# Two streams of output tiles interleaved tile by tile in an attention layer

**Profile.** How to read it: one execution, slowest core, us unless ns; L and a number is a source line. 1 busy time by engine, 2 the same in 40 slices (tenths; PEclk the granted TensorE clock), 3 DMA queues, 4 the chain that set the end, 5 groups by cost and what they waited for, 6 DMA issues and landing times.

```text
span 2431.4 us, 40159 instructions; the slowest of 8 cores (2387.9 to 2431.4 us)
## 1 busy us (share of the span) xinstructions
PE 2336.5 (96%) x12746; PEld 1134.7 (47%) x12746; DVE 1303.0 (54%) x2675; ACT 750.6 (31%) x1337; POOL 706.6 (29%) x740
## 2 busy tenths in 40 slices
PE   5999999999999999999999999999799999999998
PEld 2445555444444455544444455553344445554443
DVE  5225877555532567655543276764444337765443
ACT  3145554224300455412210155532120025552000
POOL 0100000011112777411110577711111157761110
PEclk9999999999999999999999999999999999999999
DMA  8998776877742555669893455568997436566551
GB/s 201 197 221 189 163 174 155 200 209 222 170 100 51 93 88 90 152 175 229 175 193 61 65 97 92 105 131 206 188 194 153 74 63 94 93 122 143 152 151 70
DMA packets 208828, 346.71 MB, mean 143 GB/s; under 512 B 116464, under 2 KB 116464, under 8 KB 200432
## 3 DMA queue, kind: packets, MB, share of 16 engines
q0 software_dynamic: 70144, 201.36, 42.6%
q1 hardware_dynamic: 119040, 109.08, 17.9%
q10 hardware_dynamic: 19440, 33.69, 5.3%
HBM read 411.17 MB, written 41.94 MB: 186 GB/s over the span
## 4 chain that ended last, share of the span: by engine, by line
PE 85%; DMA 11%; DVE 2%; issue 1%; ACT 1%; ACTq 0%; DVEq 0%; POOL 0%; SPq 0%; POOLq 0%
PE pj L1316 45%; PE pj L1367 24%; PE pj L1333 9%; DMA y<-xys 5%; DMA xys<-x 2%; DMA big<-otok 2%; PE pa L1412 1%; PE px L1405 1%; DMA ring<-w_v 1%; PE px L1424 1%; PE po L1443 1%; PE po L1440 1%; DMA xln<-x 1%; PE pj L1470 1%; DVE bst L926 1%
## 5 line engine op out<-in xcount | busy, mean ns | idle before, releaser
L1316 PE MATMUL pj<-ring,big 128*128 128x512 bf16 x6144 | 1355.9, 383 | 47.5 <-DVE to L1190 22.6
L1316 PEld LDWEIGHTS pj<-ring,big 128*128 128x128 f16 (+1 forms) x6144 | 602.1, 99 | 779.2 <-issue 81.1
L1367 PE MATMUL pj<-big,ring 128*128 128x512 f16 x2688 | 608.6, 379 | 9.1 <-ACT xys L712 5.1
L1367 PEld LDWEIGHTS pj<-big,ring 128*128 128x128 bf16 x2688 | 253.9, 98 | 292.9 <-issue 13.9
L958 DVE TENSOR_TENSOR big<-pj,brow 128x512 bf16<-128x512 f32 x128 | 88.5, 691 | 302.5 <-PE pj L1316 302.5
L712 ACT COPY xys<-pj 128x512 f32<-128x512 f32 x144 | 84.1, 584 | 479.5 <-PE pj L1367 479.5
L1333 PE MATMUL pj<-big,ring 128*128 128x512 f16 x1024 | 230.9, 379 | 0.0
L628 POOL DMA_DIRECT2D y<-xys x128 | 73.4, 574 | 445.4 <-DVE xys L1198 420.7
L583 POOL DMA_DIRECT2D ring<-w_qk x192 | 104.0, 559 | 325.6 <-PE pj L1316 201.4
L1018 DVE SCALAR_TENSOR_TENSOR xys<-pj,lnr,xys 128x512 f32<-128x512 f32 x144 | 107.7, 748 | 147.2 <-ACT xys L712 112.9
L1176 DVE SCALAR_TENSOR_TENSOR tf<-pj,r,c_b 128x512 f32<-128x512 f32 x128 | 95.2, 747 | 167.8 <-PE pj L1316 144.9
(11 more groups left out here) (117 smaller groups left out, 2066.8 us busy)
## 6 DMA issues: line engine op xcount, KB each, us to landing
ring<-w_qk POOLq DMA_DIRECT2D x192, 256.0 KB, 6.1
ring<-w_v POOLq DMA_DIRECT2D x64, 512.0 KB, 12.5
stg<-w_f SPq DMA_DIRECT2D x32, 1024.0 KB, 7.9
ring<-wscf POOLq DMA_DIRECT2D x64, 512.0 KB, 7.8
ring<-w_o POOLq DMA_DIRECT2D x64, 512.0 KB, 10.9
xys<-x ACTq DMA_DIRECT2D x128, 256.0 KB, 5.0
y<-xys POOLq DMA_DIRECT2D x128, 256.0 KB, 7.0
xln<-x SPq DMA_DIRECT2D x28, 1024.0 KB, 9.5
```

Source lines behind the costliest of these rows:

```text
L1316: last = tensor.matmul(bank[:, :], src(k, m), ring[c % 3][:, k * 512:(k + 1) * 512], start=(k == 0), stop=(k == NT - 1))
L1367: last = tensor.matmul(bank[:, :], ring[c % 3][:, w0:w0 + 128], rhs, start=(k == 0 and slot in (P1, P2, P5)), stop=(k == 7), skip_group_ch ...
```

**Timings so far.**

| what | before |
|---|---|
| time, median of three runs | 2429.7 us (lowest 2422.57) |
| the profiled execution: its own time | 2432.99 us |
| its span on the slowest core (core 5) | 2431.4 us |
| shortest and longest span of a core | 2387.9 us (core 0), 2431.4 us (core 5) |
| mean granted TensorE clock, core 0 and core 5 | 0.995 and 0.988 |
| TensorE, matmuls busy | 2336.5 us (96%) |
| VectorE busy | 1303.0 us (54%) |
| ScalarE busy | 750.6 us (31%) |
| GpSimd busy | 706.6 us (29%) |
| the chain that ended last: TensorE, DMA | 85%, 11% of the span |
| matmuls of V, f and o tiles (L1316) | 1355.9 us busy, 47.5 us idle before them named in the group |

**Computes.**

```python
xn = layernorm(x)                              # x: 8 x 4096 x 2048, f32
q, k, v = xn @ Wq + bq, xn @ Wk + bk, xn @ Wv + bv   # 16 heads of 128
qf, kf = elu(q) + 1, elu(k) + 1                # chunks of 128 tokens
kv_ex = exclusive cumsum over chunks of kf^T v
A = where(causal, qf kf^T, 0)                  # inside a chunk
out = (qf kv_ex + A v) / (qf ksum_ex + A.sum + 1e-6)
s = out @ Wo + bo                              # the "o" tiles
Wt = clip(round(W / mean(|W|)), -1, 1)
g = silu(layernorm(xn) @ Wt)                   # the "f" tiles
y = x + s * g
```

**Patch.** The order of the 64 tiles of f and o becomes a list: f0 to f7 of the first chunk and o0 to o3, then one f tile and one o tile in turn, the o tile four tiles behind, and four o tiles at the end. What is bound to that order follows it: the weight chunk that a tile reads, the step at which the ring's next chunk is requested (after the last tile of the chunk that it displaces), and the steps at which the residual is loaded (`xr_step`). The left over attention takes three half groups for each unit in place of four. `ln_apply`, the second half of LayerNorm, runs two steps after `ln_stats` in place of one, and the transposes of its result one step later.

```diff
@@ -79,10 +79,36 @@
         for p in range(NP)]
 
 
+def fo_order():
+
+    turn = [(0, m, False) for m in range(8)] + [(0, m, True) for m in range(4)]
+    for j in range(24):
+        turn += [(1 + j // 8, j % 8, False), ((4 + j) // 8, (4 + j) % 8, True)]
+    return turn + [(3, m, True) for m in range(4, 8)]
+
+
+FO_TURN = fo_order()
+FO_STEP = {nmo: FO0 + at for at, nmo in enumerate(FO_TURN)}
+FO_LAST = {FO_STEP[n, 7, o]: 2 * n + o for n in range(4) for o in (False, True)}
+
+
 def of_fo(i):
 
-    n, m = divmod(i - FO0, 16)
-    return n, m % 8, m >= 8
+    return FO_TURN[i - FO0]
+
+
+def xr_step(k):
+
+    at = FO_STEP[k // 8, k % 8, True]
+    if k < 4:
+        return FO0 + k
+    was = FO_STEP[(k - 4) // 8, (k - 4) % 8, True]
+    return min(max(at - 4, was + 4), at - 1)
+
+
+XR_AT = {}
+for _k in range(32):
+    XR_AT.setdefault(xr_step(_k), []).append(_k)
 
 
 NQ = 16
@@ -137,7 +163,7 @@
         return mm_group(p, QK0 + n * 8 + 7)
     if kind == "quad":
         return mm_product(p, n, P3)
-    return mm_group(p, FO0 + n * 8 + 7)
+    return mm_group(p, FO_STEP[n // 2, 7, n % 2 == 1])
 
 
 N_CHUNKS = chunk_base(NP)
@@ -214,11 +240,11 @@
     return None, None, head(hh - 1, 1)
 
 
-TAIL = {1: (27, 28, None), 3: (None, None, 28),
-        5: (28, 29, None), 7: (None, None, 29),
-        9: (29, 30, None), 11: (None, None, 30),
-        13: (30, 31, None), 15: (None, None, 31),
-        17: (31, None, None)}
+TAIL = {1: (27, 28, None), 2: (None, None, 28),
+        4: (28, 29, None), 5: (None, None, 29),
+        7: (29, 30, None), 8: (None, None, 30),
+        10: (30, 31, None), 11: (None, None, 31),
+        13: (31, None, None)}
 
 
 def tail_units(i, end):
@@ -562,8 +588,8 @@
                     n, m, o = of_fo(i)
                     if i in X_AT[p]:
                         load_x(X_AT[p][i])
-                    if i - 2 in LN_AT[p] and p > 0:
-                        transpose_x(LN_AT[p][i - 2])
+                    if i - 3 in LN_AT[p] and p > 0:
+                        transpose_x(LN_AT[p][i - 3])
                     if o and m == 7:
                         if n < 2:
                             load_bias(p, 6 + n)
@@ -644,14 +670,14 @@
                                     weight_sums(p, qd + 1)
                                 load_chunk(c0 + 4 + qd + 3)
                         continue
-                    if i < FO0 or p == 0:
-                        c = c0 + (i + 1) // 8 + 2
-                    else:
-                        c = c0 + 4 + NQ + (i + 1 - FO0) // 8 + 2
-                    if i % 8 == 7 and c < N_CHUNKS:
-                        load_chunk(c)
+                    if i < FO0 and i % 8 == 7:
+                        load_chunk(c0 + i // 8 + 3)
                         if p > 0 and i == QK0 - 9:
                             weight_sums(p, 0)
+                    if i in FO_LAST:
+                        c = chunk_base(p + 1) - 8 + FO_LAST[i] + 3
+                        if c < N_CHUNKS:
+                            load_chunk(c)
                     k = p * NG + i - 1
                     if k > FO0 and (k % NG == NG - 1 or i - 1 >= FO0):
                         n, m, o = of_fo(k % NG)
@@ -896,13 +922,10 @@
                         ternary(i)
                     if i in LN_AT[p]:
                         ln_rs(LN_AT[p][i])
-                    if i - 3 in LN_AT[p] and p == 0:
-                        copy_x(LN_AT[p][i - 3])
-                    if i >= FO0:
-                        if not o and m < 4:
-                            load_xr(p, n, m)
-                        if o and 2 <= m < 6:
-                            load_xr(p, n, m + 2)
+                    if i - 4 in LN_AT[p] and p == 0:
+                        copy_x(LN_AT[p][i - 4])
+                    for k in XR_AT.get(i, ()):
+                        load_xr(p, k // 8, k % 8)
 
         @block.vector
         def _(vector):
@@ -1164,7 +1187,7 @@
 
             def evict_f(p, n, m):
                 j = (p * 4 + n) * 8 + m
-                i = FO0 + n * 16 + m
+                i = FO_STEP[n, m, False]
                 vector.wait_ge(s_mm, mm_group(p, i))
                 if j >= 2:
                     vector.wait_ge(s_silu, j - 1)
@@ -1180,7 +1203,7 @@
 
             def evict_o(p, n, m):
                 j = (p * 4 + n) * 8 + m
-                i = FO0 + n * 16 + 8 + m
+                i = FO_STEP[n, m, True]
                 k = p * 8 + 4 + n
                 vector.wait_ge(s_mm, mm_group(p, i))
                 if m == 0:
@@ -1257,8 +1280,8 @@
                             ternary(TERN_AT[t])
                     if i in LN_AT[p]:
                         ln_stats(LN_AT[p][i])
-                    if i - 1 in LN_AT[p]:
-                        ln_apply(LN_AT[p][i - 1])
+                    if i - 2 in LN_AT[p]:
+                        ln_apply(LN_AT[p][i - 2])
 
         @block.tensor
         def _(tensor):
@@ -1285,12 +1308,9 @@
                         tensor.wait_ge(s_vev, p * 32 + n + 1)
                     elif n < FO0:
                         tensor.wait_ge(s_evq, p * 64 + n - QK0 + 1)
-                    elif (n - FO0) % 16 < 8:
-                        tensor.wait_ge(
-                            s_fev, p * 32 + (n - FO0) // 16 * 8 + n % 8 + 1)
                     else:
-                        tensor.wait_ge(
-                            s_oev, p * 32 + (n - FO0) // 16 * 8 + n % 8 + 1)
+                        n, m, o = of_fo(n)
+                        tensor.wait_ge(s_oev if o else s_fev, p * 32 + n * 8 + m + 1)
                 return bank_of(*what)
 
             def wait_chunk(c, j):
@@ -1311,7 +1331,7 @@
                 for k in range(NT):
                     if p == 0 and i + 1 < MT and k == (8 if i == 0 else 4):
                         transpose_x(i + 1)
-                    if i % 8 == 0 and k % 4 == 0:
+                    if m == 0 and k % 4 == 0:
                         wait_chunk(c, k // 4)
                     last = tensor.matmul(
                         bank[:, :], src(k, m), ring[c % 3][:, k * 512:(k + 1) * 512],
@@ -1512,10 +1532,11 @@
                             for qd in range(NQ):
                                 quad(p, qd)
                         continue
-                    if p == 0 or i < QK0:
+                    if i < FO0:
                         c = chunk_base(p) + i // 8
                     else:
-                        c = chunk_base(p) + 4 + NQ + (i - FO0) // 8
+                        n, m, o = of_fo(i)
+                        c = chunk_base(p + 1) - 8 + 2 * n + o
                     if i < MT:
                         if p == 0:
                             tensor.wait_ge(s_xc, i + 1)
@@ -1527,28 +1548,26 @@
                     if i == QK0 + 4:
                         tensor.wait_ge(s_vev, (p + 1) * 32)
 
-                    if i == FO0 + 8:
+                    if i == FO_STEP[0, 0, True]:
                         tensor.wait_ge(s_ot[0], 16 * 8 * (p + 1))
                         tensor.wait_ge(s_ot[2], 16 * 8 * (p + 1))
-                    if i == FO0 + 12:
+                    if i == FO_STEP[0, 4, True]:
                         tensor.wait_ge(s_ot[1], 16 * 8 * (p + 1))
                         tensor.wait_ge(s_ot[3], 16 * 8 * (p + 1))
                     if i < QK0:
                         rows(p, i, c, xtile, i % 8)
                     elif i < FO0:
                         columns(p, t // 4, t % 4, c)
-                    elif of_fo(i)[2]:
-                        rows(p, i, c, otile, i % 8)
                     else:
-                        rows(p, i, c, xtile, i % 8)
+                        rows(p, i, c, otile if o else xtile, m)
                     if p == 0 and 0 <= t <= LAST_SLOT:
                         attention(p, t)
                     if p > 0 and i >= FO0:
                         tail(p, i, 1)
                     if p == 0:
                         ternary(t)
-                        if i - 3 in LN_AT[p]:
-                            transpose_x(LN_AT[p][i - 3])
+                        if i - 4 in LN_AT[p]:
+                            transpose_x(LN_AT[p][i - 4])
 
     return nc
```

**Predicted.** TensorE was taken as the limit in the f and o stages; 42.6 us of waits plus 16.5 of clock gave at most 59, two thirds counted: 2429.7 - 40, about 2390, stated as 2388 us, range 2370 to 2416.

**Outcome.** New time over old: 1.0092, so slower.

The changed kernel is slower: its time over that of the kernel before is 1.0092, 95% interval 1.0051 to 1.0133 (medians of 17 runs each: 2469.58 and 2439.39 us). The ratio leaves out runs in which a whole die was granted a lower clock; the medians do not. Over the runs of that ratio the mean of the eight cores was 2422.6 us, against 2411 to 2412 us for the kernel before (in the runs beside the experiments): about half of the loss is a slower mean core, the other half a wider spread between cores.

A forecast was written before the change was run, and what follows sets the result against it.

The forecast's parts named there:

- The first half: In f and o stages, TensorE waits on VectorE's o and f evictions (22.6 and 6.8 us) because of the residual.
- the window: Time between two uses of a residual buffer in the f and o stages: eight tiles, about 28 us, after the change.
- counted the bytes: In the f and o stages, matmuls, bytes and evictions were to stay the same.
- The prediction's clock term: Lower granted clock in two f and o stages, going with idle time: some 7.5 and 9 us of matmul time.
- two thirds of 59 us: Share of the f and o stages' 42.6 + 16.5 us counted as coming back: about 40 us.
- The wait for transposed attention outputs: In f and o stages, TensorE waits 13.2 us for transposes into big; left over attention would end about two tiles earlier.
- The slower case that the prediction named: At f and o weight chunks, TensorE waits about 3 us for each of 28: near 2470 us; slower by over 2%: 0.04.

**Why the prediction was wrong.**

**The cause of the outcome.** The changed kernel is 0.9% slower because the new order of f and o tiles, with the steps for chunk requests and residual loads that are bound to it, meets the DMAs that transpose the next phase's normalised x: the y stores and residual loads land later, VectorE stands for the residual, and TensorE stands for VectorE. With the order alone put back, and the other two parts of the change kept, the ratio to the kernel before was 1.0003 (0.9953 to 1.0053), an interval that just touches the changed kernel's (1.0051 to 1.0133). With the transposes replaced by plain copies of the same bytes, the changed kernel took 0.9915 of the kernel before, and the kernel before with the same replacement 0.9923: no difference is left on the slowest core. The loss lies in the two phases whose f and o stages hold these transposes: from the first f eviction of one phase to that of the next, the mean of the cores went from 580.5 to 589.9 us and from 584.2 to 587.1 us. The phase before them became 1.6 us shorter, and the last stage 2.8 us.

**Where the mechanism was right.** The prediction held that TensorE waits because VectorE stands before the residual, and that spreading the o tiles removes this. The first half is what the chain of waits shows on the slowest core of the changed kernel too: a y store of 31.0 us, a residual load of 30.7 us into the same buffer, VectorE's addition, an f eviction, TensorE.

**The step that failed.** The prediction gave each residual buffer eight tiles, about 28 us, in place of four, and held this against the store's 7.0 us (the load's is 5.0) as if such times were constants. They are medians of a whole run, and the change itself moved them in the two stages with transposes. There a store's mean landing went from 8.6 and 8.8 us to 12.2 and 11.9 us, and the longest of a core, in the mean of the cores, from about 20 to about 32; on the slowest core one store and its load took 62 us, more than twice the window. In these stages store and load together took over 28 us in 75 of 448 uses of a buffer, 14 before. VectorE's wait for the residual rose from 66.8 to 110.1 us in the mean of the cores, all of it there (49.9 to 96.3 us), where the forecast needed it to fall. Some 57 of the 96.3 us came with sums over 28 us; that the window failed below them as well was not followed up.

**Why the landings grew.** The prediction counted the bytes and found them the same; it left out when they move. In the old order eight f tiles in a row bring no new store; in the new one there is a store and a residual load every second tile. Worked out from the traces, while a transpose was under way a y store was in flight for 10.0 of its 15.5 us before and for 20.4 of its 21.4 us after; a weight chunk was in flight during 121 and 128 of 128 transposes. With the stores and loads cut to an eighth of their bytes, or with the chunks cut to an eighth, the transposes took 11.2 and 11.4 us and TensorE had at most 1.2 us of gaps in these stages. So it takes the stream of stores and residual loads, the chunks and the transposes together. That the missing pauses are how the new order brings them together is argued and not shown: transfers that take longer overlap more whatever slows them, and an order with the same pauses and the changed steps for chunk requests and residual loads was not tried.

**The sum.** Nearly all of the loss is TensorE standing still. In the second phase, 9.4 us longer, its gaps grew from 14.5 to 22.9 us and its matmul time from 566.0 to 567.0 us; in the third, 2.9 us longer, the gaps grew by 2.6 us (means of the cores). The granted clock of the second phase's f and o stage fell from 0.984 to 0.963, but most of the half-speed time that was added (the clock records show full or half speed) lay in gaps: it cost the matmuls there 3.7 us, some 3 before. The prediction's clock term, 16.5 us to be won back on the slowest core, had the right kind (idle time and a lower granted clock come together) and the wrong sign, and it was too large: it took the whole low clock as matmul time, where by the records about 12 us fell on matmuls and the rest on gaps that the sum already held.

**The gain that never was.** The two thirds of 59 us that were to come back would not have come without transposes either. With plain copies in both, the changed order was 0.9915 and the old one 0.9923 of the kernel before (in the mean of the cores some 4.5 us apart), and VectorE's wait for the residual 57.7 and 49.8 us. A window twice as long did not shorten that wait; what did was less traffic (22.0 us in the mean of the cores with the bytes of stores and residual loads cut to an eighth, 15.4 with the chunks').

**The other terms.** The wait for transposed attention outputs, 13.2 us on the slowest core, did go, as predicted. It bought 2.8 us in the last stage (223.3 to 220.5 us) and nothing in the whole: with only the closer attention and the later LayerNorm the kernel took as long as before, and on its slowest core TensorE waited 53.6 us for VectorE (29.4 before). The slower case that the prediction named, TensorE waiting some 3 us for each f and o chunk, to near 2470 us, came near in time (the median is 2469.6 us) by luck, since its cause did not occur: TensorE waited 2.7 us for weights in all on the slowest core, and those were V's. It was right that the DMA engines were heavily loaded and wrong about who would wait for them: VectorE for the residual, and not TensorE for weights.

**Rivals that fell.** That a store waits behind the chunk requested before it on GpSimd's queue: the stores moved to ScalarE's queue landed no sooner (median 8.8 us, 8.6 on GpSimd's queue) and the ratio was 1.0187; with plain copies for the transposes, and the chunks still on the stores' queue, the mean store of these stages fell from 12.2 and 11.9 to 9.1 and 9.2 us. That the transposes, issued a step later, now meet the chunks: with the LayerNorm part put back the ratio was 1.0192. Left untested is whether the transposing itself or its small packets does the harm, since the plain copies changed both.

**What a transposing DMA costs.** In the changed order 512 KB of x took a median of 20.8 us transposed and 10.8 us copied plainly (core 2, the second f and o stage). The Trainium skill's page "Advanced Engine Details and Errata", section "X-Bar Transpose (TRN2)", says that transposing DMAs are as fast as regular ones; here, under load, the measurement decides otherwise. The 256-byte packets on SyncE's queue, 18944 in a stage with those of the attention outputs, took 31 ns each before and 47 ns after (means over eight cores and two stages), with 24 ns when stores and residual loads were cut and 35 ns when the chunks were. The Trainium skill's page "DMA: Bandwidth & Descriptors", section "Queues, rings and completion order", says that each DMA engine takes turns between the queues it has work for, a packet at a time. Packets that take longer when other queues carry more fit that, but no run here shows the turns.

**What to carry to other kernels.**

Before spreading a burst of transfers evenly, look at what its pauses were good for: if another transfer runs in them (here one that transposes, in many small packets), the same bytes without pauses can take longer. Read the landing times of the stage that the change acts in, with their tails, and not the medians of the whole run; a buffer's window is to be held against store plus load under the worst load in that stage. Here a transfer had no fixed price in stages whose DMA engines were 0.85 busy before the change: the store's mean there rose by 3 to 4 us with the same bytes. When a stage's time is taken between two events, check that the change does not move one of the events.

**What the runs showed of the hardware that was not expected.**

The same 14 MB on SyncE's queue took 43 us of all DMA engines as plain copies and loads, 64 us with transposes in the old order and 84 us in the new one (means of the eight cores over stages two and three). More DMA busy time moved about the same bytes: in the second f and o stage the engines were busy for 238 us in the changed kernel, 203 us before and 184 us with plain copies in the changed order, and they moved 191, 195 and 204 GB/s (means of the cores), so a busy DMA engine here is not one at its peak. And the disturbance needs all three streams: with the chunks cut to an eighth, stores of full size land in a mean of 4.7 us where all three streams at full size gave 12.2; with stores and residual loads cut to an eighth, the transposes land in 11.2 us where they took 21.4.
